# Mode mixing on all 128 rows of the array, and two mixing banks in the attention over heads

### What does this kernel compute?

```python
def spectral_conv(x, w1, w2):                       # x: images, 32 channels, 64, 64; M1 = M2 = 12
    x_ft = jnp.fft.rfft2(x)
    out_ft = jnp.zeros((b, w1.shape[1], h, w // 2 + 1), dtype=x_ft.dtype)
    out_ft = out_ft.at[:, :, :M1, :M2].set(jnp.einsum('bixy,ioxy->boxy', x_ft[:, :, :M1, :M2], w1))
    out_ft = out_ft.at[:, :, -M1:, :M2].set(jnp.einsum('bixy,ioxy->boxy', x_ft[:, :, -M1:, :M2], w2))
    return jnp.fft.irfft2(out_ft, s=(h, w))
...
def _L1_attn_ref(x, Wq, bq, Wk, bk, Wv, bv, Wo, bo):   # 64 items of 141 tokens, 4 heads of 16
    attn = jnp.einsum('bhnd,bhmd->bhnm', q, k) * SCALE
    attn = jax.nn.softmax(attn, axis=-1)
    out = jnp.einsum('bhnm,bhmd->bhnd', attn, v)
    ...
    return out @ Wo.T + bo
```

### Which lines change?

In the mixing the two kx halves are now contracted by one matmul on all 128 rows. The table of the transform along h puts the high kx half into rows 16 to 27 of its block of 32 instead of 0 to 11, so that the columns of one half are zero in the other half's rows. Each matmul takes the columns of both halves, 2 x 8 images three times over, again 48 columns; there are half as many matmuls. A bank now holds three ky of both halves, and the result's kx are interleaved, which the table of the inverse transform follows. In the attention over heads the result of mixing gets two banks used in turn, the sums stay in one; the scores of item b + 2 are issued before the weights of item b, and VectorE divides an item one round later.

```diff
     for g in range(TILES):
-        fh[0, g, :, :, 0, :MODES], fh[0, g, :, :, 1, :MODES] = c, -s
-        fh[1, g, :, :, 0, :MODES], fh[1, g, :, :, 1, :MODES] = s, c
+        for st in range(2):
+            x = slice(16 * st, 16 * st + MODES)
+            fh[0, g, :, st, 0, x], fh[0, g, :, st, 1, x] = c[:, st], -s[:, st]
+            fh[1, g, :, st, 0, x], fh[1, g, :, st, 1, x] = s[:, st], c[:, st]
...
-            x = slice(MODES // 2 * st, MODES // 2 * (st + 1))
+            x = slice(st, MODES, 2)
...
-        REPEAT = 6
+        REPEAT = 3
...
-        def keep_mix(copy, part, st):
-            src = PS[:, 2 * part + st, 0:HALF_KY * HALF_KX * OCT].rearrange("p (y x b) -> p y x b", x=HALF_KX, b=OCT)
-            to = Y[:, HALF_KY * part:HALF_KY * (part + 1), :, HALF_KX * st:HALF_KX * (st + 1)]
-            return copy(to.rearrange("p y b x -> p y x b"), src)
+        def keep_mix(copy, part, third):
+
+            src = PS[:, 2 * part + third, 0:3 * MODES * OCT].rearrange("p (y x b) -> p y x b", x=MODES, b=OCT)
+            y0 = HALF_KY * part + 3 * third
+            return copy(Y[:, y0:y0 + 3, :, 0:MODES].rearrange("p y b x -> p y x b"), src)
...
-                            at = OCT * (HALF_KX * y + x)
-                            for st in range(2):
-                                for odd in range(2):
-                                    ky, kx = HALF_KY * part + y, 2 * x + odd
-                                    rows, to = slice(64 * st, 64 * st + 64), slice(64 * odd, 64 * odd + 64)
-                                    result = PS[to, 2 * part + st, at:at + REPEAT * OCT].rearrange("p (r b) -> p r b", b=OCT)
-                                    images = MB[rows, ky, :, kx].unsqueeze(1).broadcast_to([2 * CH, REPEAT, OCT])
-                                    mm = pe.matmul(result, WS[rows, MODES * ky + kx, :], images, start=True, stop=True)
+                            for odd in range(2):
+                                ky, kx = HALF_KY * part + y, 2 * x + odd
+                                to = slice(64 * odd, 64 * odd + 64)
+                                bank, at = 2 * part + y // 3, 2 * OCT * (HALF_KX * (y % 3) + x)
+                                result = PS[to, bank, at:at + 2 * OCT * REPEAT].rearrange("p (r s b) -> p r s b", s=2, b=OCT)
+                                images = MB[:, ky, :, kx:kx + 17:16].rearrange("p b s -> p s b").unsqueeze(1).broadcast_to([P, REPEAT, 2, OCT])
+                                mm = pe.matmul(result, WS[:, MODES * ky + kx, :], images, start=True, stop=True)
...
-        NS, ST, MT, OUT, SUMS = 0, 2, 4, 5, 6
+        NS, ST, MT, SUMS, OUT = 0, 2, 4, 5, 6
...
                 if b >= 1:
-                    pe.wait_ge(divided, b)
+                    pe.wait_ge(sums_moved, b)
+                if b >= 2:
+                    pe.wait_ge(divided, b - 1)
...
-                        pe.matmul(ps[head(h), OUT, 0:SEQ], v, now, start=(p == 0), stop=(p == PIECES - 1))
+                        pe.matmul(ps[head(h), OUT + b % 2, 0:SEQ], v, now, start=(p == 0), stop=(p == PIECES - 1))
...
             for b in range(BATCH + 1):
+                if b + 2 < BATCH:
+                    scores(b + 2)
                 if b < BATCH:
                     weights(b)
-                if b + 2 < BATCH:
-                    scores(b + 2)
...
-                dve.tensor_tensor(AF[:, SEQ * b:SEQ * b + SEQ], ps[:, OUT, 0:SEQ], SR[:, b % 2, :], ALU.mult).then_inc(divided, 1)
+                dve.tensor_tensor(AF[:, SEQ * b:SEQ * b + SEQ], ps[:, OUT + b % 2, 0:SEQ], SR[:, b % 2, :], ALU.mult).then_inc(divided, 1)
...
-            for b in range(BATCH + 1):
+            for b in range(BATCH + 2):
...
-                if b >= 1:
-                    results(b - 1)
+                if b >= 2:
+                    results(b - 2)
```

### What does the profiler show before the change?

How to read it: one execution, slowest core, us unless ns; L and a number is a source line. 1 busy time by engine, 2 the same in 40 slices (tenths; PEclk the granted TensorE clock), 3 DMA queues, 4 the chain that set the end, 5 groups by cost and what they waited for, 6 DMA issues and landing times. The chain is left out here.

```text
span 6494.8 us, 148845 instructions
## 1 busy us (share of the span) xinstructions
PE 5258.6 (81%) x62782; PEld 3182.7 (49%) x62782; DVE 3344.6 (51%) x4638; ACT 3604.7 (56%) x6044; POOL 262.1 (4%) x37
## 2 busy tenths in 40 slices
PE   3887987888898788788788798679999996668576
PEld 2672763664574475467277276323333332246322
DVE  6657566665756656666665756520000002566565
ACT  2646556465555655555564645556666665345343
POOL 0000000000000000000000000000000000000000
PEclk9998999999899999899899899889999998789799
DMA  2110110110110110101011011100000000020000
GB/s 84 45 57 31 60 57 31 60 49 10 60 60 28 60 60 27 60 31 57 35 56 57 31 60 57 34 1 2 2 2 2 2 2 1 1 31 4 1 1 15
DMA packets 47335, 215.58 MB, mean 33 GB/s; under 512 B 38112, under 2 KB 40352, under 8 KB 41120
## 3 DMA queue, kind: packets, MB, share of 16 engines
q1 hardware_dynamic: 46560, 204.39, 8.5%
HBM read 198.66 MB, written 6.98 MB: 32 GB/s over the span
## 5 line engine op out<-in xcount | busy, mean ns | idle before, releaser
L1015 ACT ACTIVATE E<-att_ps 128x512 f32<-128x512 f32 x1278 | 750.3, 593 | 343.3 <-PE att_ps L966 343.1
L361 PE MATMUL PS<-SQ,tab 128*128 128x512 f32 x1280 | 742.1, 668 | 190.8 <-ACT SQ L522 98.0
L461 PE MATMUL PS<-tab,TT 96*128 96x128 f32 x4096 | 791.2, 274 | 0.0
L460 PE MATMUL PS<-Z,conv_now 128*128 128x128 f32 x4096 | 790.0, 274 | 0.0
L460 PEld LDWEIGHTS PS<-Z,conv_now 128*128 128x128 f32 x4096 | 650.5, 190 | 200.2 <-issue 192.5
L978 PE MATMUL att_ps<-E,XB 64*64 64x512 f32 x5112 | 719.1, 603 | 24.3 <-ACT E L1015 17.9
L966 PE MATMUL att_ps<-queries,XP 64*64 64x512 f32 x5112 | 718.9, 592 | 24.3 <-issue 11.6
L585 DVE SCALAR_TENSOR_TENSOR Z<-PS,vecs_now,RS 128x512 f32<-128x512 f32 x640 | 478.6, 748 | 501.4 <-ACT RS L526 500.1
L461 PEld LDWEIGHTS PS<-tab,TT 96*128 96x128 f32 x4096 | 619.9, 191 | 0.0
L522 ACT ACTIVATE SQ<-PS,vecs_now 128x512 f32<-128x512 f32 x640 | 434.2, 681 | 255.0 <-PE PS L461 204.9
L295 ACT COPY Y<-PS 128x288 f32<-128x288 f32 x64 | 44.8, 700 | 863.5 <-PE PS L421 863.5
(11 more groups left out here) (246 smaller groups left out, 7223.5 us busy)
## 6 DMA issues: line engine op xcount, KB each, us to landing
WS<-in_spec SPq DMA_DIRECT2D x32, 4608.0 KB, 14.5
ZW<-in_pix SPq DMA_DIRECT2D x9, 4096.0 KB, 13.4
tpr<-in_tokprm SPq DMA_DIRECT2D x1, 2939.0 KB, 9.5
att<-XP SPq DMA_DIRECT2D x9, 256.0 KB, 4.0
mha_v<-att SPq DMA_DIRECT2D x8, 288.0 KB, 9.6
result<-H SPq DMA_DIRECT2D x1, 2240.0 KB, 12.0
hid<-in_txt SPq DMA_DIRECT2D x4, 308.0 KB, 3.8
hid<-TT SPq DMA_DIRECT2D x64, 16.0 KB
```

Source lines behind the costliest of these rows:

```text
L361: pe.matmul(PS[:, YB + v % VB, :], t("mean"), SQ[:, v % YB, :], start=True, stop=True).then_inc(var_done, 1)
L460: pe.matmul(block, conv[:, :], pixels(ZT, c)[:, HBLK * k:HBLK * k + HBLK, :], start=True, stop=False)
L461: mm = pe.matmul(block, TT[0:HBLK * KRI, g, 4 * j + k, :], table, start=False, stop=True)
L1015: act.activation(E[:, j % 4, :], ps[:, j % 4, :], ACT.Exp, accum_out=SUM[:, j, bass.ds(n, 1)]).then_inc(weighed, 1)
```

### What were the times without the change?

| what | before |
|---|---|
| median of 3 runs | 6503.56 us (6496.85 to 6507.25) |
| the profiled execution's own time | 6496.62 us |
| its span | 6494.8 us |
| mean granted TensorE clock | 0.931 of full speed |
| TensorE (PE) busy | 5258.6 us, 81% |
| VectorE (DVE) busy | 3344.6 us, 51% |
| ScalarE (ACT) busy | 3604.7 us, 56% |
| matmul records | 62782 |

### What did the forecast say?

The prediction took TensorE to bound mixing and, after the change, the attention over heads. 6503.56 - 223 (mixing) - 30 (attention) = 6250 us, with 6210 to 6380 in 8 of 10 cases; faster 0.93.

### What happened to the run time?

Change in run time: -1.3%.

| what | before | after |
|---|---|---|
| median | 6505.41 us (4 runs, 6496.85 to 6510.08) | 6418.07 us (4 runs, 6416.41 to 6422.03) |
| ratio, 95% interval | 1 | 0.9867 [0.9855, 0.9879] |
| the profiled execution's own time | 6496.62 us | 6418.7 us |
| its span | 6494.8 us | 6416.9 us |
| granted TensorE clock | 0.931 | 0.928 |

What follows compares the result with a forecast made beforehand.

Steps and rivals of the forecast that it cites:

- 223 were forecast: Mixing with its idle time, over 32 layer steps: from 490 us to 249 + 18 = 267 us, 223 less.
- 27 ns a record: Mixing: each of the 9216 records left takes 27 ns, against 24.7 before, 249 us in all.
- pricing 48 columns at 44 ns: Mixing: a full-array record takes 118 ns for 128 columns, so 44 for 48; the four quadrants overlap only by 1.8.
- That the two tiles overlap: Mixing: the two tiles of 128 rows that replace four quadrants overlap in time.
- The sign that was given for it: Sign that two tiles overlap: the 128x64 matmul of 512 columns takes 252 ns a record where one lasts 626.
- The forecast's middle case: Mixing: no overlap of the two tiles, 44 ns a record, giving about 6400 us; no chance of its own stated.
- Its case for slower: Mixing: each tile takes weights, then columns, 57.6 ns a record, 531 + 18 us, 59 more, 6533 us; slower 0.04.
- The idle time in mixing: Mixing: half of the 35.4 us of idle time stays, 18 us.
- was to give 30 us: Attention over heads: two result banks take reciprocal and product out of the loop; 3.25 instead of 3.72 us an item, 30 us less.
- TensorE's own 3.11 us an item: Attention over heads: TensorE's own 199.19 us for 64 items, 3.11 each, bounds the loop after the change.

### Why the forecast had the direction and missed the size

**Main cause.** Mixing gave 89 us by the traces where 223 were forecast, because the change takes no streamed columns away from any tile of the array. Before, each of four 64x64 tiles streamed a quarter of the 18432 records, 4608 of 48 columns; now each of two 128x64 tiles streams half of 9216, again 4608 of 48 columns. A tile took 98.7 ns for a record before (454.9 us over 4608) and takes 87.1 ns after (401.3 us over 4608), 12% less. That is nearly all its own streaming: a 128x64 tile that was given six matmuls in a row started a record every 83 ns while it streamed alone, and the two tiles side by side keep those 83 ns. And much of that time is there because the columns are read from elements 128 bytes apart: with the same matmuls reading neighbouring elements, mixing fell from 401.3 to 277.5 us and the kernel from 6418 to 6308 us. No run changed the columns of the kernel before; that they set its pace too is inferred from the same stride and a pace nearly the same per tile.

**The step that failed** is the term "27 ns a record". It rested on the reading that the pace of before was set by the rate at which weights and records follow one another, so that half as many records would keep the pace of about 25 ns. Such a rate did not set the pace after the change. With a third of the columns gone (32 instead of 48) the record fell from 43.5 to 30.6 ns and the kernel to 6292.5 us, so columns set the pace; with half of the weights' columns the record stayed (45.1 ns), so weights did not. In size: 9216 records at 43.5 instead of 27 ns are 152 us. The reading came from pricing 48 columns at 44 ns, by a full-array matmul whose columns lie side by side; against that the four tiles of before seemed to overlap only 1.8-fold. By the 83 ns that a 128x64 tile needs alone for these columns, 24.7 ns are an overlap of about 3.4 (an estimate, as those tiles were of 64x64), and little was left to gain.

**That the two tiles overlap** was right. The Trainium skill, TensorEngine Tiling (Array Packing), Key Properties, states that different tiles can load weights and multiply in parallel. The runs agree: a tile alone starts a record every 83 ns, and two tiles side by side start two in the same time; with six matmuls in a row on one tile, which lets them overlap only in part, the record took 59.3 ns instead of 43.5 and the kernel 6565 us. The sign that was given for it does not show it, though: a record of 512 columns lasts 626 ns and one follows every 252, but on the full array, with one tile, records of 278 ns also follow every 118. And the forecast went from 512 contiguous columns (253 ns a record) to 48 strided ones without a price for the stride: two overlapping tiles come to 43.5 ns, hardly below the 44 that it had worked out for one tile alone.

**The forecast's middle case** (no overlap of the two tiles, 44 ns a record, about 6400 us) has nearly the measured number by luck: the tiles do overlap, and its 44 ns were those of columns that lie side by side, with which the record takes 30.1 ns. **Its case for slower** had weights and columns follow one another in each tile at 57.6 ns; neither the pace nor the part of the weights came so.

**The idle time in mixing** was put at 18 us; it was zero. Before, TensorE stood still for 0.31 and 0.55 us, before runs of 128 and 122 records, in the second part of a mixing. At 43.5 ns a record instructions are asked for more slowly, which is the likely reason that the stops are gone: 35 us. With 32 columns or with neighbouring ones, at 30 ns a record, they came to 1 to 2 us in all.

**The attention over heads** was to give 30 us and gave 11: alone it made the kernel 0.998 times as long [0.9969, 0.9991]. That reciprocal and product leave the loop was right; VectorE's wait for the moved sums is gone. That TensorE's own 3.11 us an item would then set the end, at 3.25 us, was wrong: its matmuls' wait for the division (41.0 us) gave way to 29.4 us of stalls for which the profile shows no cause, and an item still takes 3.56 us on average (its exponentials start from 5710.3 to 5934.7 us, 63 steps). The stalls come about every 3.8 us, as far apart as the 16 KB blocks of the instruction queue (47 in 180 us, one in 3.8 us), and they wander through an item's code, which has 240 weight loads and matmuls. That the supply of instructions is the new limit is the likeliest reading, and not shown: a run with about half of the columns kept the stretch at 243 us, but at a granted clock of 0.50. The Trainium skill, Runtime: NRT & Kernel Launch, Instruction fetch mechanics, has instructions arrive in 16 KiB blocks of 256 and calls the cost of a block's border mostly hidden. The trace agrees on the block's size; stalls of 0.3 to 0.6 us, about once per block, do not look hidden.

**The rest of the sum.** In the profiled executions 24 us were lost in the global attention, whose code is unchanged, at a granted clock of 0.98 instead of 1.00. A kernel with the new attention and the old mixing spent 1228 us there, against 1213 before and 1238 after, so most of the difference appears without the rewritten mixing; what causes it is open.

### What carries over to other kernels?

Before counting on fewer matmuls, count the columns that each tile of the array has to stream: where two row tiles become one with the same number of columns, the matmuls halve and that count does not. Then ask how the streamed elements lie in memory, and price a matmul by one that reads in the same way: reading neighbours was worth more here than the change itself (110 us against 87, with the values of the transform left out). A loop taken off the critical path pays only as far as the next limit, so look for the next one there.

### What did the runs show of the hardware?

- Two 128x64 tiles on the same rows stream side by side: alone a tile started a record of 48 strided float32 columns every 83 ns, and both together started two in that time.
- A record of 48 float32 columns whose elements lie 128 bytes apart takes 43.5 ns on two such tiles, 0.91 ns a column; one of 32 columns takes 30.6 ns. The 512 contiguous columns of another 128x64 matmul take 253 ns, 0.49 ns a column, and 48 columns from runs of 16 neighbours 30.1 ns or, if another limit holds them there, less. The Trainium skill, SBUF — State Buffer, in its section Door 1: The DMA port swizzle, says that accesses within one 16-byte line run at full bandwidth and that each step to a new line pays a penalty. The runs agree in direction; no run here tried other distances.
- Halving a weight load (64 to 32 columns on 128 rows) did not shorten the record of 48 strided columns: 43.5 and 45.1 ns.
- With fewer columns streamed in the attention over heads, the granted clock was 0.50 there (the level of 1.2 GHz) instead of 1.00 (2.4 GHz), and the stretch became no shorter (240 and 243 us).
